# Sorted expert tiles dealt to three lanes, one for each weight buffer set

## What was changed

The n-th entry of the list no longer takes the n-th sorted tile. For n below 63 it takes tile (n mod 3) * 21 + n div 3: the three buffer sets walk through tiles 0 to 20, 21 to 41 and 42 to 62. Entries 63 to 78 take their own number, as before. These numbers are worked out on VectorE at the start of the kernel (n div 3 as n * 171 shifted right by 9) in eight small instructions, into `place_of`, which takes the place of the partition number `pid` in two instructions of the list. Nothing else changes: number of entries, loads' conditions, buffers, and the loop over the entries.

```diff
+    NLANE, BY3, SHIFT = (PAIRS - 1) // 3, 171, 9
+    assert all(n * BY3 >> SHIFT == n // 3 for n in range(P))
...
+        lane_i = [sb(f"lane_i{k}", [P, 1], i32) for k in range(2)]
+        lane = [sb(f"lane{k}", [P, 1]) for k in range(5)]
+        place_of = sb("place_of", [P, 1])
...
             ends = r_te[c]
-            then(V.tensor_scalar(r_le[:, :], ends[:, :], pid[:, 0:1], None, ALU.is_le))
+            then(V.tensor_scalar(r_le[:, :], ends[:, :], place_of[:, 0:1], None, ALU.is_le))
             V.tensor_tensor(r_st[:, :], r_le[:, :], ends[:, :], ALU.mult)
             then(V.tensor_reduce(r_e[:, :], r_le[:, :], AX.X, ALU.add))
             V.tensor_reduce(r_s[:, :], r_st[:, :], AX.X, ALU.max)
             then(V.tensor_scalar(r_oh[:, :], iota[:, 0:NE + 1], r_e[:, 0:1], None, ALU.is_equal))
-            V.tensor_tensor(r_x4[:, 0:1], pid[:, :], r_s[:, :], ALU.subtract)
+            V.tensor_tensor(r_x4[:, 0:1], place_of[:, :], r_s[:, :], ALU.subtract)
...
             last = nc.vector.tensor_copy(padt2[:, :, E], pad_i[:, 1, :])
             last.then_inc(s["dve_init"], 1)
+
+            def lanes():
+                made = [0]
+
+                def then(ins):
+                    made[0] += 1
+                    ins.then_inc(s["dve_lane"], 1)
+                    dve.wait_ge(s["dve_lane"], made[0])
+
+                third, rest, at, tail, off = lane
+                V = nc.vector
+                dve.wait_ge(s["dve_init"], 4)
+                then(V.tensor_scalar(lane_i[0][:, :], pid[:, :], float(BY3), None, ALU.mult))
+                then(V.tensor_scalar(lane_i[1][:, :], lane_i[0][:, :], SHIFT, None, ALU.arith_shift_right))
+                then(V.tensor_copy(third[:, :], lane_i[1][:, :]))
+                then(V.scalar_tensor_tensor(rest[:, :], third[:, :], -3.0, pid[:, :], ALU.mult, ALU.add))
+                then(V.scalar_tensor_tensor(at[:, :], rest[:, :], float(NLANE), third[:, :], ALU.mult, ALU.add))
+                V.tensor_scalar(tail[:, :], pid[:, :], float(3 * NLANE), None, ALU.is_ge)
+                then(V.tensor_tensor(off[:, :], pid[:, :], at[:, :], ALU.subtract))
+                then(V.scalar_tensor_tensor(place_of[:, :], off[:, :], tail[:, 0:1], at[:, :], ALU.mult, ALU.add))
+
+            lanes()
             dve.wait_ge(s["pe_wf"], 1)
```

More of the change, by code:

```diff
@@ L284, in vit_tower @@
                  "m_sc0 m_sc1 m_sc2 m_sc3 ld_p0 ld_p1 ld_p2 ld_p3 ld_p4 ld_p5 ld_p6 ld_p7 c_first c_out c_gated "
-                 "out_done ld_b1 pe_b1 dve_b1 r_hot").split()
+                 "out_done dve_lane ld_b1 pe_b1 dve_b1 r_hot").split()
         s = {n: sem(n) for n in names}
```

## The computation

```python
probs = jax.nn.softmax(jnp.einsum('bld,ed->ble', x, Wr), axis=-1)
top_p, top_idx = jax.lax.top_k(probs, 2)
gating = jnp.sum(jax.nn.one_hot(top_idx, 16) * top_p[..., None], axis=-2)
gate_e = jnp.moveaxis(gating, -1, 0)

def step(y, params):
    W1e, b1e, W2e, b2e, ge = params      # W1e 192 x 768, W2e 768 x 192
    h = jax.nn.gelu(jnp.einsum('bld,df->blf', x, W1e) + b1e, approximate=False)
    out = jnp.einsum('blf,fd->bld', h, W2e) + b2e
    return (y + ge[..., None] * out, None)
y, _ = jax.lax.scan(step, jnp.zeros_like(x), (W1, b1, W2, b2, gate_e))
return x + y
```

## Where the time went without the edit

| | |
|---|---|
| median of 3 runs | 858.05 us (855.87 to 860.21) |
| profiled execution, its own time | 857.42 us |
| span of the profile | 855.6 us |
| PE busy | 708.3 us (83%) |
| DVE / ACT / POOL busy | 455.5 / 371.8 / 350.8 us |
| matmuls of line 442 | 2844, 178.1 us busy |
| matmuls of line 454 | 1896, 175.0 us busy |
| PE's share of the chain that ended last | 56% |

### Profiler output for the unedited kernel

One profiled execution on the slowest core, in us unless ns is written; L12 is line 12 of the kernel. 1 busy time (PEld: TensorE's weight loads), 2 busy tenths in 40 slices (PEclk: granted clock), 3 DMA queues, 4 the chain that ended last, 5 costly groups with the idle time before them and its releaser, 6 DMA issues.

```text
span 855.6 us, 22648 instructions
## 1 busy us (share of the span) xinstructions
PE 708.3 (83%) x7828; PEld 601.8 (70%) x7828; DVE 455.5 (53%) x1293; ACT 371.8 (43%) x890; POOL 350.8 (41%) x534
## 2 busy tenths in 40 slices
PE   0785799999999999988438799999789978888980
PEld 0663567767777667766328699989689878877980
DVE  7101447887888887886643344434333333333338
ACT  0232267766666666667213333434233332333344
POOL 7752224577777777776741122222121211111220
PEclk9995599999999999999658999999999999999995
DMA  7618433434444444440814938376998787688349
GB/s 194 126 35 227 100 85 84 102 110 120 118 113 109 117 116 105 109 105 27 215 56 119 248 117 219 96 185 168 261 233 210 208 219 204 166 218 222 107 147 331
DMA packets 120314, 129.42 MB, mean 151 GB/s; under 512 B 17569, under 2 KB 110754, under 8 KB 119906
## 3 DMA queue, kind: packets, MB, share of 16 engines
q1 hardware_dynamic: 111506, 107.91, 49.9%
q0 software_dynamic: 8720, 20.36, 8.0%
HBM read 144.15 MB, written 32.34 MB: 206 GB/s over the span
## 4 chain that ended last, share of the span: by engine, by line
PE 56%; issue 13%; DVE 12%; POOL 9%; DMA 3%; SPq 3%; ACT 2%; POOLq 1%; DVEq 0%; ACTq 0%
PE BK L442 20%; PE BK L454 19%; PE BK L705 4%; PE BK L790 3%; POOL slot_rows L1607 3%; PE BK L831 2%; POOL rs L1556 2%; DVE negmax L1320 2%; PE BK L810 2%; POOL hr L1596 1%; PE BK L842 1%; DVE hr L581 1%; PE BK L757 1%; DMA level_patches<-pixels 1%; PE BK L430 1%
## 5 line engine op out<-in xcount | busy, mean ns | idle before, releaser
L476 ACT ACTIVATE pixels<-BK,b1t 128x128 f32<-128x128 f32 x474 | 131.3, 376 | 261.1 <-PE BK L442 261.1
L592 POOL DMA_INDIRECT pair_rows<-shared x79 | 76.0, 962 | 314.9 <-DVE shared L558 310.7
L442 PE MATMUL BK<-shared 64*128 64x128 f32 x2844 | 178.1, 275 | 28.9 <-issue 26.5
L442 PEld LDWEIGHTS BK<-shared 64*128 64x128 f32 x2844 | 171.5, 189 | 36.7 <-issue 33.9
L454 PE MATMUL BK<-shared,pixels 64*128 64x192 f32 x1896 | 175.0, 327 | 13.8 <-issue 9.2
L454 PEld LDWEIGHTS BK<-shared,pixels 64*128 64x128 f32 x1896 | 155.9, 186 | 15.8 <-issue 11.6
L1320 DVE TENSOR_REDUCE negmax<-BK 128x6 f32<-128x1536 f32 x64 | 112.4, 1757 | 24.7 <-PE BK L810 23.4
L1111 ACT ACTIVATE shared<-BK 128x1536 f32<-128x1536 f32 x64 | 92.8, 1450 | 7.5 <-PE BK L831 7.1
L543 DVE TENSOR_TENSOR shared<-shared 128x1 int32<-128x1 f32 x79 | 12.6, 160 | 146.6 <-PE BK L430 146.6
L1607 POOL DMA_INDIRECT slot_rows<-xr,adr x64 | 64.8, 1013 | 36.5 <-issue 13.7
L556 DVE TENSOR_TENSOR shared<-BK,shared 128x192 f32<-128x192 f32 x79 | 28.3, 358 | 90.4 <-PE BK L454 89.4
(11 more groups left out here) (199 smaller groups left out, 1039.3 us busy)
## 6 DMA issues: line engine op xcount, KB each, us to landing
shared<-ew SPq DMA_DIRECT2D x164, 288.0 KB
shared<-ew SPq DMA_DIRECT2D x82, 576.0 KB
shared<-qk_parts SPq DMA_DIRECT2D x112, 96.0 KB
shared<-slot_rows SPq DMA_DIRECT2D x79, 104.0 KB, 3.8
shared<-eb SPq DMA_DIRECT2D x82, 96.0 KB
qk_parts<-shared SPq DMA_DIRECT2D x32, 192.0 KB, 2.0
shared<-qk_parts SPq DMA_DIRECT2D x16, 288.0 KB
shared<-pair_rows SPq DMA_DIRECT2D x9, 384.0 KB, 8.1
```

The costliest lines, as they stand in the source:

```text
L442: last = nc.tensor.matmul(H[p][h * HC + c], w1h[w][rows, (k + h) % NK, c * P:(c + 1) * P], xtT[p][rows, k, :], start=(c == 0 and k == 0), ...
L476: last = nc.scalar.activation(hT[p][:, c * P:(c + 1) * P], H[p][c], ACT.Gelu, bias=b1t[:, c, t:t + 1])
L592: nc.gpsimd.indirect_dma_start(pair_d, bass.IndirectOffsetOnAxis(t_dst[:, t:t + 1], 0), ysum[t % NB][:, :], None).then_inc(s[f"m_sc{t % NB ...
```

## Expected

TensorE was taken to bound the loop while weights are there, with full DMA engines starving it during load triples. Terms of -40.5, +1.5, +2 and some 1 us gave -36: 822 us, 814 to 834 in 8 of 10 cases.

## Timing with the edit

Change in run time: -4.6%.

| | before | with lanes |
|---|---|---|
| median | 859.02 us (855.87 to 860.21) | 818.71 us (818.09 to 821.64) |
| ratio | | 0.9543, 95% interval 0.9507 to 0.9579 |
| profiled execution, its own time | 857.42 us | 819.02 us |
| span | 855.6 us | 817.2 us |
| PE busy | 708.3 us (83%) | 701.2 us (86%) |

The medians here are of four executions each; the 858.05 us ahead of the change was of the first three. One single execution further down, 894.32 us of the kernel with its 41 loads in a row, was in a slower state than its twin (878.43 us) and is compared with nothing.

The account below looks back on a forecast made before the run.

Parts of the forecast that it names:

- The fed pace and the size of the gap: Loop over entries: 4.14 us an entry without loads; entries 1 to 63 took 4.79, 40.5 us more than fed, nearly all recoverable.
- rows or the scatter: Rival: the loop's gaps come from row loads and the scatter, so stay; start adds 4 us, 862 us; slower given 0.02.
- Full DMA engines as the only reason: Starved stretch of the loop: PE busy 14.2 of 20 us because weight loads fill the DMA engines at 258 GB/s.
- Three loads in a row against one with two entries' time to land: Entries 1 to 63: triples of loads, 3.5 MB in 12.4 us, mostly become single loads with two entries' time to land.
- The sum: Whole kernel: -40.5 for the gaps, +1.5 tail, +2 start, some 1 us of lane collisions: -36 us.
- The count: Weight loads over 63 entries: some 18 with lanes, from 16 experts and two seams, where there were about 45.
- The start: Entries 1 and 2 need experts not preloaded, 2.4 MB, 9 us mostly hidden behind entry 0: costs 1 to 3 us.
- The tail: Entries 63 to 71, still in order, keep their 10 us loss; one or two more loads add 1 to 2 us.
- The eight instructions: Eight small VectorE instructions at the kernel's start fall where VectorE is nearly idle and cost nothing.

Follow-up runs that it names:

- the kernel with its 41 loads in a row: The kernel before with its load conditions replaced by a fixed pattern, all 41 loads in entries 20 to 60, one each: 878.43 us.

## Looking back

### Why the prediction was right in its time and wrong in its reason

The forecast was 822 us, within 814 to 834; the kernel took 818.71 us, 0.9543 of before (0.9507 to 0.9579).

**The main cause.** The change takes away 19 of 41 weight loads, and in the kernel before each load made SyncE, the engine that issues them, slower than TensorE. For every entry of the list SyncE reads three values into registers and issues five DMAs; it comes round in 3.63 us when the loads' conditions are false and typically in 5.18 us when weights are loaded, while TensorE needs 4.14 us. Over entries 1 to 71 there were 41 loads, 3.63 + 1.55 x 41 / 71 = 4.53 us an entry; with lanes there are 22, 3.63 + 1.55 x 22 / 71 = 4.11 us, just below TensorE's pace. The time that the loop lost against 4.14 us an entry fell from 52.2 to 13.2 us. Over a loop without loads SyncE spent 78.0 us more on issuing weights before (1.90 us a load) and 40.8 us with lanes (1.85 us a load): the difference, 37.2 us, is about the 39.0 us that were won. That issuing is enough to make such gaps is shown twice: with each load cut to a fifth of its bytes the kernel before still lost 37.7 us, and with no loads at all but three more reads per entry on SyncE the kernel with lanes took 906.96 us, 99.5 us lost. With no loads and no added reads 1.7 us were lost, in either order.

**The fed pace and the size of the gap: right.** Entries without loads at 4.14 us, and entries 1 to 63 at 4.79, gave 40.5 us that could be had there; 35.1 us were had. Without loads the kernel before took 806.77 us, so that the gaps were rightly put down to weight loads, not to rows or the scatter.

**Full DMA engines as the only reason: the step that failed.** The prediction set a fed stretch beside a starved one, in which the DMA engines were full at 258 GB/s and TensorE busy for 14.2 of 20 us, and read the second as a limit of bytes. Its bytes were even counted low: three loads are 3.83 MB with their biases, 309 GB/s over 12.4 us, and not 3.5 MB. That stretch was one of seven loads in a row, in which both limits are near: by issuing alone, 5.18 us a round, TensorE would be busy for 16 of 20 us. It was taken to speak for all. With each load cut from 1248 to 240 KB, in the same order, the kernel still took 842.01 us, and 37.7 of the 52.2 us stayed lost while the DMA engines were busy for 0.4 of the time. With all bytes kept, but two of the four weight DMAs of each load issued by ScalarE, it took 838.43 us and lost 31.9 us. So bytes do bind in long runs of loads, where one W2 took 11.9 us to arrive in that kernel, but issuing alone loses some 36 us. The two limits overlap, and what each had of the 52.2 us can't be told to the end: fewer bytes alone gave back 14.5 us, fewer issues on SyncE alone 20.3 us.

The page DMA: Bandwidth & Descriptors of the Trainium skill, section "Issuing engines are not separate DMA queues", says that issuing from several engines saves only the sequencer's time, usually small beside the DMA. The 20.3 us that a second issuer gave agree with a saving of that kind; small it was not here, because 1.55 us for a load stand in a program that is already 88% as long as TensorE's.

**Three loads in a row against one with two entries' time to land: wrong.** The prediction held that a single load is as good as free, as it has two entries' time to land. The same 41 loads spread over entries 1 to 71, mostly one in two, took 869.08 us, more than the triples (857.01 us beside it). Here the number of loads decides, with the slack that SyncE has between them. With lanes the 15 loads of the first 63 entries mostly stand among entries without loads, in which SyncE wins back 0.5 us each. How the 39 us divide between fewer loads and better places was not measured.

**The sum.** It came out at -36 us; the profile gives -38.4: 0.5 at the start, -35.1 for entries 1 to 63, -3.8 for entries 63 to 71. That it is so close is partly luck: nearly all of 40.5 us was too much, and a tail and a start forecast as costs made up for it. The time is right because the change removes loads, and so relieves either limit.

**The count: right with lanes, too high before.** 18 loads instead of about 45 in 63 entries were forecast; it was 15 instead of 35: there 13 experts are loaded in order, two of them with a single tile. With 6 before and 7 after in the tail, that is 19 fewer in all.

**The start: size off, and small.** 1 to 3 us were forecast for the two experts that are not preloaded. Entry 1 started 0.5 us later, and 1.0 us was lost ahead of entry 3.

**The tail: size off the other way.** It was to keep the 10 us that it lost (8 entries at 4.14 us are 33.1 us, not 33.2) and cost 1 to 2 more; entries 63 to 71 took 3.8 us less, 39.6 against 43.4, with one load more than before. SyncE reaches it after four entries without a load; in order it came there from three loads and a single entry without. That its lead is what makes the difference is likely, and not shown.

**The eight instructions: right.** Alone they gave 0.9995 of the time (0.9953 to 1.0037).

### What to carry to other kernels

Time the issuing engine's round like any other engine's: list its DMAs over one iteration with a load and one without, and set both beside the compute engine's iteration. A queue that waits for nobody all through a loop (3.7 us of waits in 375 here) is a candidate for the limit, even if the page counts none of its work as busy and the DMA engines look full. To tell it from a limit of bytes, cut the bytes and keep the issues, or add to the issuer's program and move no bytes. A DMA that was skipped by its condition still cost its issuer the reads, the address and the issue here, so fewer true conditions save bytes and issuing time, but not the 3.63 us of the round itself.

### What the runs showed that I had not expected

- A round of SyncE with every weight DMA skipped takes 3.63 us, of which the issues themselves are 1.04 us (0.55 + 0.35 + 0.07 + 0.07); one read of a value with its register work and check costs 0.6 us, by the kernel with three more of them ((5.45 - 3.63) / 3). The Trainium skill, DMA: Bandwidth & Descriptors, section "Latency and other measured facts", gives about 600 ns as the floor of a tensor_load; the instruction alone took 0.27 us here, and 0.6 us only with what surrounds it.
- The usual issue of a true DMA does not get shorter with its bytes: the two halves of W1 took 1.50 us to issue at 576 KB and 1.49 us at 48 KB, and 0.55 us when skipped.
- Issues take over 1 us longer now and then (a bias 1.46 instead of 0.33 us), in part with the bytes: the mean load costs 1.62 us of issuing with 240 KB, 1.90 us whole, and 2.28 us with all 41 in a row and the DMA engines full. What made the spread pattern lose 65.1 us, where the plain rounds sum to 28 us, stays partly open.
- Taking issues away from SyncE left long gaps, up to 6.0 us, in bursts of loads in order. In the longest TensorE stood for 3.78 us, for a W2 issued 11.9 us before, and its granted clock then fell to 0.50, at which 24 matmuls took 4.21 instead of 2.19 us.
